# Second mixture of an image-text model: both weight parts in one 384-column down product, three output banks in turn

**Trace summary.** How to read it: one execution, slowest core, us unless ns; L and a number is a source line. 1 busy time by engine, 2 the same in 40 slices (tenths; PEclk the granted TensorE clock), 3 DMA queues, 4 the chain that set the end, 5 groups by cost and what they waited for, 6 DMA issues and landing times.

```text
span 1195.7 us, 20265 instructions
## 1 busy us (share of the span) xinstructions
PE 1047.1 (88%) x7257; PEld 815.0 (68%) x7257; DVE 737.7 (62%) x1760; ACT 531.6 (44%) x950; POOL 103.7 (9%) x146
## 2 busy tenths in 40 slices
PE   5888755999778999999899999989999997899998
PEld 2666524899645766667577666757666674799998
DVE  0765449666675666666656666666666664475663
ACT  0452111455215545544554554455455445555552
POOL 1001027000001010010101001010100101000000
PEclk9888755999958999999999999999999999899999
DMA  9200001222112103103112130131031030323200
GB/s 343 70 1 1 1 0 36 61 82 76 46 45 57 39 9 97 45 0 97 45 36 61 44 93 4 45 97 45 0 97 45 1 87 1 108 74 93 55 13 16
DMA packets 36937, 64.67 MB, mean 54 GB/s; under 512 B 7225, under 2 KB 22881, under 8 KB 36129
## 3 DMA queue, kind: packets, MB, share of 16 engines
q1 hardware_dynamic: 36896, 64.13, 19.0%
HBM read 41.78 MB, written 0.44 MB: 35 GB/s over the span
## 4 chain that ended last, share of the span: by engine, by line
PE 73%; DVE 14%; ACT 7%; issue 4%; DMA 1%; POOL 1%; ACTq 0%; SPq 0%; DVEq 0%; POOLq 0%
PE bank L687 11%; PE bank L856 9%; PE bank L1476 8%; PE bank L1427 8%; PE bank L1441 6%; PE bank L1970 6%; PE bank L1400 5%; PE bank L911 3%; ACT probs L1527 3%; PE bank L1377 2%; PE bank L1364 2%; DVE minus_max L1656 2%; PE bank L1448 2%; DVE xn L185 2%; PE bank L329 1%
## 5 line engine op out<-in xcount | busy, mean ns | idle before, releaser
L1656 DVE TENSOR_REDUCE minus_max<-bank 96x2 fp32r<-96x576 f32 x288 | 212.0, 750 | 71.3 <-PE bank L1400 69.1
L1527 ACT ACTIVATE probs<-bank 96x576 f32<-96x576 f32 x288 | 170.3, 641 | 59.6 <-PE bank L1427 57.0
L1400 PE MATMUL bank<-qk_stack 127*96 127x288 f32 x576 | 163.8, 371 | 9.3 <-DVE minus_max L1656 7.0
L1427 PE MATMUL bank<-qk_stack 128*96 128x288 f32 x576 | 122.3, 325 | 24.6 <-ACT probs L1527 23.3
L1427 PEld LDWEIGHTS bank<-qk_stack 128*96 128x96 f32 x576 | 75.2, 164 | 85.4 <-ACT probs L1527 77.1
L687 PE MATMUL bank<-xT,w 128*128 128x288 f32 x384 | 113.6, 421 | 6.8 <-ACT xT L1500 6.8
L1400 PEld LDWEIGHTS bank<-qk_stack 127*96 127x96 f32 x576 | 86.5, 169 | 47.7 <-DVE minus_max L1656 27.5
L1476 PE MATMUL bank<-w,hidT 128*96 128x192 f32 x576 | 110.1, 328 | 0.7 <-ACT hidT L1534 0.7
L1441 PE MATMUL bank<-probs,v_ext 128*32 128x288 f32 x1152 | 101.6, 426 | 1.8
L1476 PEld LDWEIGHTS bank<-w,hidT 128*96 128x96 f32 x576 | 89.2, 162 | 4.0 <-issue 2.8
L1534 ACT ACTIVATE hidT<-bank,m_cols 128x288 f32<-128x288 f32 x96 | 48.0, 500 | 83.7 <-PE bank L687 83.7
(11 more groups left out here) (307 smaller groups left out, 1854.1 us busy)
## 6 DMA issues: line engine op xcount, KB each, us to landing
qk_stack<-qk_parts SPq DMA_DIRECT2D x96, 216.0 KB, 3.6
w<-in_w SPq DMA_DIRECT2D x12, 576.0 KB, 6.0
w<-in_w_a SPq DMA_DIRECT2D x12, 384.0 KB, 4.8
patches<-in_patches SPq DMA_DIRECT2D x4, 1024.0 KB, 10.0
gate_up_w<-in_gate_up_a SPq DMA_DIRECT2D x8, 384.0 KB, 3.3
gate_up_w<-in_gate_up_b SPq DMA_DIRECT2D x16, 192.0 KB, 4.0
w<-in_w_b SPq DMA_DIRECT2D x16, 192.0 KB, 4.9
down_w<-in_down SPq DMA_DIRECT2D x8, 288.0 KB, 3.7
```

The source lines that it names most:

```text
L1400: last = nc.tensor.matmul(bank[0:TILE, 2 * (u % 2) + r, 0:TOK], qk_stack[0:SHIFT_ROW, b, 2 * g + r, 0, j * TILE:(j + 1) * TILE], qk_stack[ ...
L1427: last = nc.tensor.matmul(bank[0:TILE, 2 * (u % 2) + r, 0:TOK], qk_stack[:, b, 2 * g + r, 1, t * TILE:(t + 1) * TILE], qk_stack[:, b, 2 * ...
L1527: nc.scalar.activation(probs[0:TILE, u % 4, :, :], bank[0:TILE, 2 * (u % 2):2 * (u % 2) + 2, 0:TOK], ACT.Exp, scale=float(DH) ** -0.5).the ...
L1656: nc.vector.tensor_reduce(minus_max[:, j, 2 * g:2 * g + 2], bank[0:TILE, 2 * (u % 2):2 * (u % 2) + 2, 0:TOK], AX.X, ALU.max, negate=True). ...
```

**Starting point.**

| what | value |
|---|---|
| time, median of 3 | 1196.04 us (1194.77 to 1197.79) |
| the profiled execution's own time | 1197.37 us |
| its span in the trace | 1195.7 us |
| TensorE busy, whole span | 1047.1 us (88%) |
| VectorE busy, whole span | 737.7 us (62%) |
| ScalarE busy, whole span | 531.6 us (44%) |
| down products of the second mixture (L1970) on the chain that ended last | 6% |
| from 1040.0 us to the end: TensorE busy | 147.67 of 155.7 us |
| the same stretch: VectorE busy | 94.84 us |

**Computes.**

```python
p = softmax(x @ gate_weight.T)              # 576 tokens x 8 experts
g = p where (token, expert) is among the picked scores, else 0
h[e] = gelu(x @ w1[e] + b1[e])              # 576 x 768
y = x + sum_e g[:, e] * (h[e] @ w2[e] + b2[e])   # 576 x 192
```

**Patch.** The two parts of a down weight lie one behind the other for each chunk, so one product with the high activations can take both as 384 columns. Each tile's output is now 384 wide: the first half collects high x high and low x high, the second half high x low. One tile fills most of a bank, so five tiles take the banks 5, 6 and 7 in turn, and a tile waits until the tile three before it was saved or added. `H2s` and `y_early` get a second half, the adds handle 384 columns, and five additions at the end sum the halves. The counting rounds and some low parts also stand elsewhere in the programs of TensorE and VectorE.

```diff
-        OUT_BANK, OUT_COL = (5, 5, 6, 6, 7), (0, D, 0, D, 0)
+        OUT_BANKS = (5, 6, 7)
-        y_early = [lb(f"y_early{e}", [128, T2, D]) for e in range(EARLY)]
-        H2s = lb("H2s", [128, T2, D])
+        y_early = [lb(f"y_early{e}", [128, T2, 2, D]) for e in range(EARLY)]
+        H2s = lb("H2s", [128, T2, 2, D])
...
+        OUTS = [f"e{e}" for e in range(EARLY + 1)] + ["bias"] + [f"e{e}" for e in range(EARLY + 1, E2)]
+        def nth_out(group, t):
+            return T2 * OUTS.index(group) + t
+        def out_bank(group, t):
+            return OUT_BANKS[nth_out(group, t) % len(OUT_BANKS)]
+        def wait_out_bank(pe, group, t):
+            before = nth_out(group, t) - len(OUT_BANKS)
+            if before < 0:
+                return
+            if before < T2 * EARLY:
+                pe.wait_ge(y_saved, before + 1)
+            else:
+                pe.wait_ge(y_added, adds_before(OUTS[before // T2]) + before % T2 + 1)
...
             def down(e, t):
-                if t % 2 == 0:
-                    if 1 <= e <= EARLY:
-                        pe.wait_ge(y_saved, 3 * (e - 1) + t // 2 + 1)
-                    if e > EARLY:
-                        pe.wait_ge(y_added, adds_before("bias" if e == 3 else f"e{e - 1}") + min(t + 2, T2))
+                wait_out_bank(pe, f"e{e}", t)
...
-                    for x, w in ((hid2_high, 0), (hid2_high, 1), (hid2_low, 0)):
...
-                        last = nc.tensor.matmul(bank[0:ROWS2[t], k, col:col + D], hid[:, t * 128:t * 128 + ROWS2[t]],
-                                                parts[:, w, c, :], start=begins, stop=ends)
-                if t % 2 or t == T2 - 1:
-                    last.then_inc(down2_done, 1)
+                    if c < H2C - 1:
+                        nc.tensor.matmul(to, high, parts[:, :, c, :], start=(c == 0), stop=False)
+                        nc.tensor.matmul(to[:, 0:D], low, parts[:, 0, c, :], start=False, stop=False)
+                    else:
+                        nc.tensor.matmul(to[:, 0:D], low, parts[:, 0, c, :], start=False, stop=False)
+                        nc.tensor.matmul(to, high, parts[:, :, c, :], start=False, stop=True).then_inc(down_done, 1)
...
             def bias_products():
                 for t in range(T2):
-                    if t % 2 == 0:
-                        pe.wait_ge(y_added, adds_before(f"e{EARLY}") + min(t + 2, T2))
+                    wait_out_bank(pe, "bias", t)
...
             for m in range(H2C):
                 up_first(1, m)
-                if m == 2:
-                    total(0)
-            total(1)
+            total(0)
             for t in range(T2):
                 down(0, t)
                 if t % 2 == 0:
-                    total(2 + t // 2)
+                    total(1 + t // 2)
...
-            def add(t, src, gate):
-                to = H2s[0:ROWS2[t], t, :]
+            def add(t, src, gate, both=True):
+                to = H2s[0:ROWS2[t], t, 0:1 + both, :]
...
-            lows(2, range(4))
+            lows(2, range(2, H2C))
             dve.wait_ge(ties_ranked, 1)
...
-            lows(2, range(4, H2C))
             weights_low(3, True)
             weights_low(4, False)
+            step(nc.vector.memset(H2s[:, :, 1, :], 0.0))
             dve.wait_ge(h2_in, 16 * len(FLAT_PIECES))
...
-            dve.wait_ge(y_added, T2 * len(ADDS))
+            for t in range(T2):
+                dve.wait_ge(y_added, adds_before(f"e{E2 - 1}") + t + 1)
+                nc.vector.tensor_tensor(H2s[0:ROWS2[t], t, 0, :], H2s[0:ROWS2[t], t, 0, :], H2s[0:ROWS2[t], t, 1, :],
+                                        ALU.add).then_inc(y_summed, 1)
```

More of the change, by code:

```diff
@@ L1349, in layers_sync_loop @@
                 n = tokens.stop - tokens.start
-                sp.dma_start(H2s[row:row + n, t, :], H[first:first + n, i, :]).then_inc(h2_in, 16)
+                sp.dma_start(H2s[row:row + n, t, 0, :], H[first:first + n, i, :]).then_inc(h2_in, 16)
             for e in range(3, E2):
@@ L1740, in build @@
         act2_ready = sem("act2_ready")
-        down2_done = sem("down2_done")
         h2_in = sem("h2_in")
@@ L1754, in build @@
         y_added = sem("y_added")
+        y_summed = sem("y_summed")
         W_BASE = 2 * E1
@@ L1847, in adds_before, with outs_by @@
             return T2 * ADDS.index(group)
+        OUTS = [f"e{e}" for e in range(EARLY + 1)] + ["bias"] + [f"e{e}" for e in range(EARLY + 1, E2)]
+        def nth_out(group, t):
+            return T2 * OUTS.index(group) + t
+        def outs_by(group, t):
+            return E1 * TILES + nth_out(group, t) + 1
+        def out_bank(group, t):
[8 more added lines that the diff above has]
+                pe.wait_ge(y_added, adds_before(OUTS[before // T2]) + before % T2 + 1)
         def last_rstd(pool, b):
@@ L1915, in mix2_store @@
             for t in range(T2):
-                sp.wait_ge(y_added, adds_before(f"e{E2 - 1}") + t + 1)
-                sp.dma_start(flat[t * 128:t * 128 + ROWS2[t], :], H2s[0:ROWS2[t], t, :]).then_inc(stored, 16)
+                sp.wait_ge(y_summed, t + 1)
+                sp.dma_start(flat[t * 128:t * 128 + ROWS2[t], :], H2s[0:ROWS2[t], t, 0, :]).then_inc(stored, 16)
             sp.wait_ge(stored, 16 * T2)
@@ L1957, in down @@
                 parts = down2_of(e)
-                k, col = OUT_BANK[t], OUT_COL[t]
+                to = bank[0:ROWS2[t], out_bank(f"e{e}", t), 0:2 * D]
+                tokens = slice(t * 128, t * 128 + ROWS2[t])
                 for c in range(H2C):
@@ L1965, in down @@
                         pe.wait_ge(hid2_lo, acts_by(e, H2C - 1))
-                    for x, w in ((hid2_high, 0), (hid2_high, 1), (hid2_low, 0)):
-                        hid = x[:, c, :, :].rearrange("p b n -> p (b n)")
-                        begins = c == 0 and x is hid2_high and w == 0
-                        ends = c == H2C - 1 and x is hid2_low
-                        last = nc.tensor.matmul(bank[0:ROWS2[t], k, col:col + D], hid[:, t * 128:t * 128 + ROWS2[t]],
-                                                parts[:, w, c, :], start=begins, stop=ends)
-                if t % 2 or t == T2 - 1:
-                    last.then_inc(down2_done, 1)
+                    high = hid2_high[:, c, :, :].rearrange("p b n -> p (b n)")[:, tokens]
+                    low = hid2_low[:, c, :, :].rearrange("p b n -> p (b n)")[:, tokens]
+                    if c < H2C - 1:
[4 more added lines that the diff above has]
+                        nc.tensor.matmul(to, high, parts[:, :, c, :], start=False, stop=True).then_inc(down_done, 1)
             def total(t):
@@ L1994, in bias_products @@
                 for t in range(T2):
-                    if t % 2 == 0:
-                        pe.wait_ge(y_added, adds_before(f"e{EARLY}") + min(t + 2, T2))
[L1997 to L2001, removed]
+                    wait_out_bank(pe, "bias", t)
+                    nc.tensor.matmul(bank[0:ROWS2[t], out_bank("bias", t), 0:D], s_gateT[:, t * 128:t * 128 + ROWS2[t]],
+                                     b2_rows[:, :], start=True, stop=True).then_inc(down_done, 1)
             pe.wait_ge(g_in, 80)
@@ L2028, in mix2_tensor @@
                 if m % 2:
-                    total(5 + m // 2)
+                    total(4 + m // 2)
             for t in range(T2):
@@ L2032, in mix2_tensor @@
                 if t % 2:
-                    total(8 + t // 2)
+                    total(7 + t // 2)
             for m in range(H2C):
@@ L2036, in mix2_tensor @@
                 if m == 1:
+                    total(9)
+                if m == 3:
                     total(10)
-                if m == 3:
-                    rank_ties()
+            rank_ties()
             for t in range(T2):
@@ L2090, in save @@
             def save(e, t):
[L2091 to L2097, removed]
+                act.wait_ge(down_done, outs_by(f"e{e}", t))
+                nc.scalar.activation(y_early[e][0:ROWS2[t], t, :, :].rearrange("p w n -> p (w n)"),
+                                     bank[0:ROWS2[t], out_bank(f"e{e}", t), 0:2 * D], ACT.Copy).then_inc(y_saved, 1)
             nc.scalar.activation(act_carrier[:, :], eps5[0:1, 0:1], ACT.Gelu_apprx_tanh)
@@ L2118, in mix2_scalar @@
                 if e < EARLY:
-                    save(e, 2)
-                    save(e, 4)
+                    for t in range(1, T2):
+                        save(e, t)
                 if e == EARLY:
@@ L2176, in settle, with add_products @@
                 step(nc.vector.tensor_reduce(s_least[:, :], s_ok[:, :], AX.X, ALU.max))
-            def add(t, src, gate):
-                to = H2s[0:ROWS2[t], t, :]
+            def add(t, src, gate, both=True):
+                to = H2s[0:ROWS2[t], t, 0:1 + both, :]
                 nc.vector.scalar_tensor_tensor(to, src, gate, to, ALU.mult, ALU.add).then_inc(y_added, 1)
-            def add_products(group, nth, gate_of):
-                dve.wait_ge(y_added, adds_before(group)) if adds_before(group) else None
```

(46 more changed lines are left out.)

**Estimate beforehand.** TensorE was taken to bound the stage. Gains of 2.3 + 1.2 + 2.1 us against losses of 0.9 + 1.1 + 3.6 + 0.5 came to near nothing: 1196.5 us, no change, range 1190 to 1202.

**Effect.** New time over old: 1.0084, so slower.

The change makes the kernel slower by 0.8%: 1206.26 us (median of 4, 1204.17 to 1208.65) against 1196.32 us (median of 4, with one execution more than in the table of before), a ratio of 1.0084 with a 95% interval of 1.0061 to 1.0107.

The account below looks back on a forecast made before the run.

Parts of the forecast that it names:

- The gain of the wide product: Down products: 384 columns about 170 ns, the narrow one 109, against 327 for three; 0.05 us saved per chunk and full tile.
- The start: Stage start: first count product moved behind all up products removes a 1.75 us wait; about 2.3 us gained with expert 0.
- The place and length of the stands: Experts 4 and 5: tile 3, due at 1152.2, waits for tile 0's add ending near 1155.3; about 3 us each.
- The price of a stand: Net loss 1.8 us each for experts 4 and 5, 0.9 for expert 2, 1.1 at bias products; expert 3 level.
- The end: End of the kernel: the doubled last add and the sum of halves cost 0.5 us.
- The strongest way to the faster side: Down products: pair near 240 ns and adds early enough to hide the stalls, giving 1187 us; chance of faster 0.28.

Follow-up runs that it names:

- a fourth bank: The changed kernel with bank 4 taken as a fourth output bank from the bias products on, VectorE's order kept: 1196.91 us, 1.0011 of before.

**Why the prediction was wrong.**

The prediction said no change, 1196.5 us in a range of 1190 to 1202; the kernel took 1206.26, against 1196.32 before.

The main cause: with three output banks in turn, the fourth tile of an expert must wait until VectorE has added the first, and VectorE's program does other work before that add: the low parts of the next weights and, in experts 4 and 5, the adds of the saved results of experts 0 and 1 (the early adds). TensorE stands, and behind the stands its clock falls. With the first tile's add moved ahead of that work, the second's ahead of the low parts and the bias adds one low part earlier, the kernel took 1188.77 us: 17.5 less than with the change, and faster than before it. In the traces, experts 2 to 5 took 90.37 us with the change and 73.54 with the adds moved, 16.8 of those 17.5.

**The gain of the wide product: right.** Forecast was a pair of a wide and a narrow product at about 0.28 us and a gain of 1.05 us for each of experts 6 and 7 and 1.2 for expert 1; a pair took 0.285 and these experts gained 0.95, 0.98 and 0.99. The parts of the pair came out otherwise and made up for each other: 0.20 us from the wide product's start to the narrow one's and 0.09 on to the next, where 0.17 and 0.109 were forecast.

**The start: near in size, not in mechanism.** Moving the first counting round behind the up products was to remove its wait of 1.75 us and some of the next, 2.3 us in all with expert 0; the start and expert 0 gained 1.91. But a wait of 1.94 us stands at the second round now, where it was 0.92, so the waits gave only 0.73 us. The other 1.2 us are about what the wide products gave in expert 1; no run separates them.

**The place and length of the stands: right.** In experts 4 and 5 the first add was to end 6.7 us after the chain of down products went on and to hold TensorE about 3 us; it ended 6.7 us after (1129.71 to 1136.41 in expert 4), and the stand was 2.73. Here the Trainium skill's page Perfetto Trace Analysis, in its section Matmuls, says that independent groups of products should rotate through PSUM banks so that emptying one overlaps the next group's products. The trace agrees for experts 6 and 7, where the add comes in time and no wait is seen, and not for experts 2 to 5, where VectorE comes to the add late.

**The price of a stand: the step that failed.** The prediction took "a net loss of 1.8 each" for experts 4 and 5, the stand less the gain; they lost 3.55 and 3.70. It took 0.9 for expert 2, which lost 2.93. For the bias products, which give each tile its gates times `b2` within expert 3's stretch, it took 1.1, with expert 3 itself level; the stretch lost 4.27. What it left out is the clock. After the stand in expert 4 the granted clock fell: pairs of the last tile that need 0.26 us took 0.48 until the expert's end, and in expert 2 full pairs took 0.53 in place of 0.285, which is the lower of the clock's two levels, 1.2 GHz, and not 2.4, and in the stretch of experts 4 and 5 the mean clock was 0.92 where it had been 1.00. The Trainium skill's page TensorE: Matmul & The Clock Gate, section "A second HAM failure mode: psum-queue depth-cycling", tells of a kernel cycling through PSUM banks whose short idles make the clock swing between its two levels; this trace agrees, with products at half rate and at full rate within one expert.

The test was to fill the stands with products of no use: the clock stayed at 1.00 in experts 2, 4 and 5, and the kernel took 1199.69 us, 6.6 less, though the adds came no sooner (in expert 4, 2.49 us of filling and 0.42 of waiting took the place of the stand of 2.73). Filling gave back 1.48 and 1.61 of the 1.75 and 1.90 us by which the forecast was short in experts 4 and 5, and 1.46 of the 2.03 in expert 2, but only 1.04 of the 3.17 in expert 3, where the clock still fell to a mean of 0.93. So the clock is shown as the cause in experts 2, 4 and 5; in expert 3 it is read from the granted clock alone. An estimate of the clock's whole share is one less the mean clock, times the length, summed over experts 2 to 5: 8.7 us with the change and 1.7 with the adds moved, 7.0 apart. The waits sum to 10.1 (2.48, 1.33, 0.83 and twice 2.73), and 0.17 is left of them with the adds moved; both differences together make 16.9, near the 16.8 measured.

**The end: mis-sized.** Forecast was 0.5 us for the wider last add and the sums; from the last product to the end the change cost 2.29 us (2.88 to 5.17), because all five sums, 1.42 us in a row, stand behind the last add and every store waits for its sum. With each sum right behind its tile's last add the stretch took 3.45 us; the time of the whole kernel was too unsteady to show that.

Together: the forecast lost 0.5 us in all, and the stage lost 11.9 in the two traces. Of the 11.4 between, 3.65 come from experts 4 and 5, 2.03 from expert 2, 3.17 from expert 3, 1.79 from the end, and 0.77 from gains that came out smaller than forecast. The median lies 9.8 us from the forecast; it need not agree with the traces to a microsecond, as the two executions traced differ by 5.1 us in the unchanged layers ahead of the stage. The strongest way to the faster side, adds that come early enough, named 1187 us; that is what the reordered kernel nearly reached, with 1188.77, though by the adds alone and with pairs at 0.285 us, not 0.24.

What stays open: behind the bias products the clock fell with three banks (a mean in expert 3 of 0.86 with the change, 0.92 with the adds moved, 0.93 with the stands filled) and stayed at 1.00 with a fourth bank. The length of the wait there does not sort these: two of the three that fell had only 0.15 to 0.17 us of it at the bias products, and the one that held had 1.01. No run tells why.

**What to carry to other kernels.**

When output tiles take turns in fewer banks than there are tiles, the emptying engine gets a deadline: look up in its program what stands before the first add, and put the adds that free a bank ahead of work that nobody waits for. Count a stand of TensorE as more than its length: here filling the stands, which kept the clock up in three experts of four and brought no add sooner, alone gave back 5.6 of the 16.8 us that came back with the adds moved. A last step split into a sum and a store should go tile by tile, so that only the last tile's share is exposed.

**What the runs showed of the hardware.**

After stands of 2.5 to 2.7 us in an otherwise busy stretch the granted clock fell (a mean of 0.92 in experts 2, 4 and 5, with products at half rate); after waits of 1.06 us in experts 4 and 5 with four banks it stayed at 1.00. The fall came some 1.6 us after TensorE had gone on in expert 4 and 0.4 us in expert 5, and the same stand in expert 2 (2.48 and 2.50 us) went with a mean clock of 0.92 in one execution and 0.86 in another, that in expert 4 (2.73 and 2.77 us) with 0.92 and 0.85. A VectorE add of 384 columns took 0.610 us and one of 192 took 0.409 (medians), so doubling the width cost half as much again.
